# Correlation weights folded ahead of the experts, and expert groups that overlap at their seams

### What is the reference?

```python
x = x + tanh(g_ffn[0]) * ffn(layernorm(x))          # 8 experts
#   ein = rows sorted to experts (8, 2560, 256)
#   h = relu(einsum('ecd,edf->ecf', ein, W1));  eout = einsum('ecf,efd->ecd', h, W2)
#   out = eout[flat] (or the row itself, if over capacity) * factor
x = x + tanh(g_xattn[1]) * correlation_attention(layernorm(x), ctx)
#   q = x @ Wq + bq;  k = ctx @ Wk + bk;  v = ctx @ Wv + bv
#   c = qf.real * kf.real - 1j * qf.imag * kf.imag,  qf = rfft(q), kf = rfft(k)
#   corr = irfft(c), mean over heads and channels -> top 9 delays -> weighted sum of delayed v
```

### What was edited?

The fold moves from the start of the combination stage into a block ahead of the experts' loop. There it shares the block with the transposing loads of the first group; its matrix and row parts are stored to device memory, and the combination loads them again. In the experts' loop the sums of two rows share a bank, so that two groups have banks of their own; the first two hidden chunks of the next group are issued between the last back products of this one, and ScalarE and VectorE split these two before they copy the sums out. The last two experts are peeled off the loop. In the combination four gathers, not eight, go ahead of the first power.

```diff
+def fold_correlation(nc, ctx, K, banks, sem, rows_turned):
...
+        @block.sync
+        def _(sp):
+            rows_turned(sp, 0, 0)
+
+        @block.scalar
+        def _(act):
+            for i, w in enumerate((K.Wq1, K.Wk1)):
+                act.dma_start(raw[:, i], w.rearrange("(c p) d -> p c d", p=P)).then_inc(loaded, 16)
+            for b, v in ((bq, K.bq1), (bk, K.bk1)):
+                act.dma_start(b[:, :], v.rearrange("(c p) -> p c", p=P), allow_slow_non_contiguous=True
+                              ).then_inc(loaded, 16)
+            act.wait_ge(made, 4)
+            act.dma_start(K.folded, gm[:, :, :]).then_inc(kept, 16)
+            act.wait_ge(parts, 6)
+            act.dma_start(K.fold_row.rearrange("i x -> (i x)").rearrange("(o y) -> o y", o=1),
+                          part[:, :, :].rearrange("o i x -> o (i x)")).then_inc(kept, 16)
+            act.wait_ge(kept, 32)
...
 def experts(nc, ctx, K):
...
-    yb = [psum(f"yb{s}") for s in range(SC)]
+    yb = [psum(f"yb{i}") for i in range(4)]
...
+    with ExitStack() as prep:
+        fold_correlation(nc, prep, K, yb, sem, rows_turned)
...
-        with eng.Fori(0, E // 2) as j:
+        with eng.Fori(0, E // 2 - 1) as j:
             for i in range(2 * ng):
                 yield 2 * ng * j + i, i, j
+        j = E // 2 - 1
+        for i in range(2 * ng):
+            yield 2 * ng * j + i, i, j
+
+    def out_of(p, s):
+        return yb[2 * p + s // 2][:, s % 2 * D:(s % 2 + 1) * D]
...
+            begin(0, 0)
+            for f in range(2):
+                hidden(0, 0, 0, f)
             for q, i, j in groups(pe):
                 ep, p = i // ng, i % 2
-                if i % ng == 0:
-                    pe.wait_ge(wsplit, 2 * (2 * j + ep) + 2)
-                pe.wait_ge(rl[p], 64 * (ng * j + i // 2 + 1))
-                for f in range(FC + 2):
-                    if f < FC:
-                        hidden(q, ep, p, f)
-                    if f >= 2:
-                        back(q, ep, f - 2)
+                for f in range(2, FC):
+                    hidden(q, ep, p, f)
+                    back(q, ep, p, f - 2)
+                if not last(q, E * ng, 1):
+                    begin(i + 1, j)
+                for f in range(2):
+                    if not last(q, E * ng, 1):
+                        hidden(q + 1, (i + 1) // ng % 2, (i + 1) % 2, f)
+                    back(q, ep, p, FC - 2 + f)
...
             for q, i, j in groups(act):
...
+                for f in range(2, FC):
+                    high_part(q, f)
+                if not last(q, E * ng, 1):
+                    for f in range(2):
+                        high_part(q + 1, f)
                 act.wait_ge(used, RING + (q + 1) * FC)
                 act.wait_ge(stored, 16 * q + 16)
-                for s in range(0, SC, 2):
-                    cp = act.activation(ys[:, s, :], yb[s][:, 0:D], ACT.Copy)
-                cp.then_inc(ysa, 1)
-                act.wait_ge(ysa, q + 2)
-                act.wait_ge(ysd, q + 2)
+                act.activation(ys[:, 0:2, :].rearrange("p s d -> p (s d)"), yb[i % 2 * 2][:, :], ACT.Copy
+                               ).then_inc(ysa, 1)
+                act.wait_ge(ysa, q + 3)
+                act.wait_ge(ysd, q + 3)
...
 def combine_and_correlate(nc, ctx, K):
...
-    with ExitStack() as prep, nc.Block() as block:
...
+            sp.dma_start(dft[:, :], K.dft).then_inc(w_loaded, 16)
+            sp.dma_start(gm[:, :, :], K.folded).then_inc(w_loaded, 16)
+            sp.dma_start(brow[:, :], K.fold_row).then_inc(w_loaded, 16)
...
-            for r in range(AHEAD):
+            for r in range(AHEAD // 2):
                 gather(r, r, r // 2)
             deviations(0, 0)
+            for r in range(AHEAD // 2, AHEAD):
+                gather(r, r, r // 2)
```

More of the change, by code:

```diff
@@ L1188, in _, with sb @@
             dve.wait_ge(wsplit, 2)
+def fold_correlation(nc, ctx, K, banks, sem, rows_turned):
+    DX = D + 1
+    def sb(name, shape, dt=F32):
+        return ctx.enter_context(nc.sbuf_tensor("d_" + name, shape, dt))
+    raw, wT = sb("fold_raw", [P, 2, DC, D]), sb("fold_wT", [P, 2, DC, D])
+    bq, bk = sb("fold_bq", [P, DC]), sb("fold_bk", [P, DC])
+    gm = sb("fold_gm", [P, DC, DX])
+    rest, part = sb("fold_rest", [1, 3, DX]), sb("fold_part", [1, 3, DX], BF16)
+    loaded, turned, copied, multiplied, parts, made, kept = (sem("fold_" + x) for x in (
+        "loaded", "turned", "copied", "multiplied", "parts", "made", "kept"))
+    with nc.Block() as block:
+        @block.sync
[14 more added lines that the diff above has]
+            act.wait_ge(kept, 32)
+        @block.tensor
+        def _(pe):
+            pe.wait_ge(loaded, 64)
+            for i in range(2):
+                mm = transpose_square(pe, banks[i], raw[:, i], K.ident)
+            mm.then_inc(turned, 1)
+            pe.wait_ge(copied, 1)
+            for m in range(DC):
+                for c in range(DC):
+                    pe.matmul(banks[2 + m][:, 0:D], wT[:, 0, c, m * P:(m + 1) * P], wT[:, 1, c, :],
+                              start=c == 0, stop=c == DC - 1)
+                for c in range(DC):
+                    pe.matmul(banks[2 + m][:, D:DX], wT[:, 0, c, m * P:(m + 1) * P], bk[:, c:c + 1],
+                              start=c == 0, stop=c == DC - 1)
+            for c in range(DC):
+                pe.matmul(banks[0][0:1, 0:D], bq[:, c:c + 1], wT[:, 1, c, :], start=c == 0, stop=c == DC - 1)
+            for c in range(DC):
+                mm = pe.matmul(banks[0][0:1, D:DX], bq[:, c:c + 1], bk[:, c:c + 1], start=c == 0, stop=c == DC - 1)
+            mm.then_inc(multiplied, 1)
+        @block.vector
+        def _(dve):
+            dve.wait_ge(turned, 1)
+            for i in range(2):
+                ins = dve.tensor_copy(wT[:, i].rearrange("p c d -> p (c d)"), banks[i][:, :])
+            ins.then_inc(copied, 1)
+            dve.wait_ge(multiplied, 1)
+            for m in range(DC):
+                dve.tensor_copy(gm[:, m, 0:D], banks[2 + m][:, 0:D]).then_inc(made, 1)
+                dve.tensor_copy(gm[:, m, D:DX], banks[2 + m][:, D:DX]).then_inc(made, 1)
+            dve.tensor_scalar(rest[:, 0, :], banks[0][0:1, 0:DX], float(P), None, ALU.mult).then_inc(parts, 1)
+            for i in range(3):
+                dve.wait_ge(parts, 2 * i + 1)
+                dve.tensor_copy(part[:, i, :], rest[:, i, :]).then_inc(parts, 1)
+                if i < 2:
+                    dve.wait_ge(parts, 2 * i + 2)
+                    dve.tensor_tensor(rest[:, i + 1, :], rest[:, i, :], part[:, i, :], ALU.subtract
+                                      ).then_inc(parts, 1)
@@ L1209, in experts @@
     tT = sb("tT", [P, 2, 2, DC, G], BF16)
-    hT = sb("hT", [P, RING, 2, G], BF16)
-    ys = sb("ys", [P, SC, D])
     hb = [psum(f"hb{i}") for i in range(2)]
-    yb = [psum(f"yb{s}") for s in range(SC)]
+    yb = [psum(f"yb{i}") for i in range(4)]
     wl, wc, wsplit = sem("w_loaded"), sem("w_high"), sem("w_split")
@@ L1217, in experts, with rows_turned @@
         "h_mm", "h_high", "h_low", "h_used", "y_dve", "y_act", "stored"))
+    def rows_turned(sp, q, p):
+        for part in range(2):
+            for c in range(DC):
+                at = part * D + c * P
+                sp.dma_start(tT[:, p, part, c, :], K.parts[bass.ds(q * G, G), at:at + P], transpose=True
+                             ).then_inc(rl[p], 16)
+    with ExitStack() as prep:
+        fold_correlation(nc, prep, K, yb, sem, rows_turned)
+    hT = sb("hT", [P, RING, 2, G], BF16)
+    ys = sb("ys", [P, SC, D])
     def groups(eng):
-        with eng.Fori(0, E // 2) as j:
+        with eng.Fori(0, E // 2 - 1) as j:
             for i in range(2 * ng):
                 yield 2 * ng * j + i, i, j
+        j = E // 2 - 1
[3 more added lines that the diff above has]
+        return yb[2 * p + s // 2][:, s % 2 * D:(s % 2 + 1) * D]
     with nc.Block() as block:
@@ L1228, in _ @@
         def _(sp):
[L1229 to L1237, removed]
+            rows_turned(sp, 1, 1)
             with sp.Fori(1, E * ng // 2) as k:
@@ L1240, in _ @@
                     sp.wait_ge(hmm, (2 * k + p - 1) * FC)
-                    rows_turned(2 * k + p, p)
+                    rows_turned(sp, 2 * k + p, p)
         @block.gpsimd
@@ L1277, in hidden, with back @@
                 mm.then_inc(hmm, 1)
-            def back(q, ep, f):
+            def back(q, ep, p, f):
                 pe.wait_ge(hl, q * FC + f + 3)
@@ L1285, in back @@
                     for hp, wp in ((0, 0), (0, 1), (1, 0)):
-                        mm = pe.matmul(yb[s][:, 0:D], hT[:, f % RING, hp, s * P:(s + 1) * P],
+                        mm = pe.matmul(out_of(p, s), hT[:, f % RING, hp, s * P:(s + 1) * P],
                                        w2[:, ep, wp, f * D:(f + 1) * D],
-                                       start=f == 0 and hp == 0 and wp == 0, stop=f == FC - 1 and hp == 1)
```

(56 more changed lines are left out.)

### What did one profiled run look like?

One profiled execution on the slowest core, in us unless ns is written; L12 is line 12 of the kernel. 1 busy time (PEld: TensorE's weight loads), 2 busy tenths in 40 slices (PEclk: granted clock), 3 DMA queues, 4 the chain that ended last, 5 costly groups with the idle time before them and its releaser, 6 DMA issues. The chain is left out here.

```text
span 3375.4 us, 93347 instructions
## 1 busy us (share of the span) xinstructions
PE 2957.9 (88%) x29326; PEld 2104.2 (62%) x29326; DVE 2268.5 (67%) x4966; ACT 1762.4 (52%) x3413; POOL 1089.5 (32%) x2118
## 2 busy tenths in 40 slices
PE   3999999999999610599999999987997979999998
PEld 2777777777777410366666666656885865555554
DVE  3888888888888687222222222226885768999997
ACT  1666666666666345222222222224553338888886
POOL 3233333333333167310111001006774902333333
PEclk8999999999999855799999999998998999999999
DMA  3555555555555132322222221113442652232332
GB/s 96 143 146 146 146 146 146 146 146 146 146 148 149 39 123 97 105 63 56 71 76 76 51 76 53 49 45 99 123 122 80 164 137 79 86 92 88 86 88 63
DMA packets 429024, 348.79 MB, mean 103 GB/s; under 512 B 197459, under 2 KB 404310, under 8 KB 428886
## 3 DMA queue, kind: packets, MB, share of 16 engines
q1 hardware_dynamic: 356342, 244.19, 28.2%
q10 hardware_dynamic: 56448, 54.54, 4.8%
q0 software_dynamic: 16096, 48.25, 4.5%
HBM read 164.73 MB, written 142.77 MB: 91 GB/s over the span
## 5 line engine op out<-in xcount | busy, mean ns | idle before, releaser
L1274 PE MATMUL d_hb<-d_tT,d_w 128*128 128x512 bf16 x1920 | 464.0, 381 | 140.8 <-DMA d_tT<-parts 108.7
L1332 DVE SCALAR_TENSOR_TENSOR d_hT<-d_hb,d_hT 128x512 bf16<-128x512 f32 x320 | 220.9, 692 | 538.1 <-ACT d_hT L1312 538.1
L1312 ACT ACTIVATE d_hT<-d_hb 128x512 bf16<-128x512 f32 x320 | 190.8, 597 | 544.4 <-PE d_hb L1274 543.6
L1286 PE MATMUL d_yb<-d_w,d_hT 128*128 128x256 bf16 x3840 | 458.4, 273 | 0.0
L1286 PEld LDWEIGHTS d_yb<-d_w,d_hT 128*128 128x128 bf16 x3840 | 375.8, 98 | 94.7
L1274 PEld LDWEIGHTS d_hb<-d_tT,d_w 128*128 128x128 bf16 x1920 | 185.2, 98 | 330.0 <-issue 121.2
L786 DVE TENSOR_REDUCE a_negm<-a_s 128x8 f32<-128x1024 f32 x256 | 312.2, 1219 | 97.2 <-PE a_s L531 96.9
L687 ACT ACTIVATE a_pT<-a_st,a_maddT 128x1024 f32<-128x1024 f32 x256 | 285.1, 1114 | 2.8 <-PE a_st L545 1.6
L1948 PE MATMUL h_bank<-h_xT,h_wf 128*128 128x512 bf16 x1024 | 265.3, 382 | 15.8 <-DMA h_xT<-parts 15.8
L1960 PE MATMUL h_bank<-h_wp,h_hT 128*128 128x256 bf16 x2048 | 265.1, 273 | 0.7 <-DVE h_hT L2169 0.7
L1960 PEld LDWEIGHTS h_bank<-h_wp,h_hT 128*128 128x128 bf16 x2048 | 200.3, 98 | 78.1 <-DVE h_hT L2169 1.0
(11 more groups left out here) (293 smaller groups left out, 6275.2 us busy)
## 6 DMA issues: line engine op xcount, KB each, us to landing
stacked<-a_stg SPq DMA_DIRECT2D x256, 128.0 KB
a_qst<-stacked SPq DMA_DIRECT2D x128, 192.0 KB
a_kst<-stacked SPq DMA_DIRECT2D x128, 192.0 KB
parts<-a_zeros SPq DMA_DIRECT2D x128, 160.0 KB
eout<-d_ys ACTq DMA_DIRECT2D x40, 512.0 KB
xres<-x SPq DMA_DIRECT2D x128, 128.0 KB, 2.1
a_cin<-ctx SPq DMA_DIRECT2D x128, 128.0 KB, 2.8
stacked<-a_stg ACTq DMA_DIRECT2D x128, 128.0 KB
```

The source lines that it names most:

```text
L1274: mm = pe.matmul(bank[:, 0:G], w1[:, ep, wp, c * FF + f * P:c * FF + (f + 1) * P], tT[:, p, tp, c, :], start=k == 0, stop=k == 5)
L1286: mm = pe.matmul(yb[s][:, 0:D], hT[:, f % RING, hp, s * P:(s + 1) * P], w2[:, ep, wp, f * D:(f + 1) * D], start=f == 0 and hp == 0 and wp ...
L1312: act.activation(hT[:, f % RING, 0, :], hb[f % 2][:, 0:G], ACT.Relu).then_inc(hh, 1)
L1332: dve.scalar_tensor_tensor(hT[:, f % RING, 1, :], hb[f % 2][:, 0:G], 0.0, hT[:, f % RING, 0, :], ALU.max, ALU.subtract).then_inc(hl, 1)
```

### How fast was the old version?

| What | Value |
|---|---|
| Time, median of three | 3376.48 us (3372.85 to 3376.53) |
| Profiled execution: time, span | 3377.03 us, 3375.4 us |
| TensorE matmul busy | 2957.9 us (88%) |
| VectorE, ScalarE, GpSimd busy | 2268.5, 1762.4, 1089.5 us |
| Granted TensorE clock, 1395 to 2260 us | 1.00 |
| TensorE busy, 1395 to 2260 us | 832.93 of 865 us |
| TensorE busy, 2260 to 2290 us | 9.89 of 30 us |
| TensorE busy, 2290 to 2530 us | 229.33 of 240 us |

### What happened to the run time?

The edit saved 1.5% of the run time.

The kernel after takes 3326.16 us (median of four runs, 3321.56 to 3326.93), the kernel before 3374.66 us beside it: 48.5 us less, a ratio of 0.9854 with a 95% interval of 0.9837 to 0.9871. The profiled execution has a span of 3325.3 us.

A forecast was written before the change was run, and what follows sets the result against it. The prediction took TensorE to bound the kernel in the experts' stage. Its terms, -24 + 15 - 21.5 - 2 = -32.5 us, gave 3344 us, with a range of 3336 to 3352 us.

The forecast's parts named there:

- the size of the seams: Experts' stage: two hidden chunks of the next group between the last back products save about 24 us for 39 seams.
- 7.1 us of "issue": Experts' stage: TensorE's idle time ended by issue between groups, 7.1 us, ascribed to the loop's jumps and left out.
- The 15: Ahead of the experts: the fold at its new place starts them near 1400 instead of 1385, +15 us.
- The 21.5: Start of the combination: with the whole fold gone, the gathers' block starts about 21.5 us sooner.
- the 2 us forecast: Combination: behind four gathers, not eight, the first power comes up to 3 us sooner, of which 2 are counted.
- The prediction's way of becoming slower: Ahead of the experts: stores and barriers take 60 us, not 20; about 3384 us; slower given chance 0.03.

### Why was the prediction right in kind and too small?

The main cause of the measured 48.5 us is the experts' stage: its groups now run into each other. With that alone (the last two experts peeled off the loop with it), and the fold and the gathers as before, the kernel took 3337.2 us against 3377.3, 40.1 us less; with the fold alone moved it took 10.1 us less. The two together give 50.2 us, within the scatter of the measured 48.5 (by the interval, 43.5 to 55.0 us).

The step that failed was the size of the seams. A seam is the passage from one group of expert rows to the next, 39 in all; at three of them the experts' loop of before jumped back to its start. A hidden chunk, an eighth of a group's inner width, goes from TensorE's matmuls through ScalarE's Relu (its high half) and VectorE (its low half) back to TensorE. The prediction took 24 us for the seams, from 25.0 us that TensorE idled until VectorE's first low half, and left out 7.1 us of "issue" as the jumps', although the change takes one of the three jumps away. From the first hidden weights to the last copy the stage shrank by 37.7 us. Two things were missed.

- The idle time shown before a matmul is less than the seam loses. Group after group the distance was 21.57 us on average where no jump lay between, and 20.84 us where TensorE never waits: 0.73 us in each of 36 seams, 26.1 us. The idle column shows some 20 us for them (25.0 us less 1.76, 1.88 and 1.41 at the jumps), and 0.46 us at a seam whose third chunk came 0.6 us late.
- The seams with a jump belong to the change too. They were 25.4 to 26.6 us apart and lost 14.9 us, of which the issue column showed 7.1. At the first of them TensorE came back after 2.4 us and then waited another 1.8 us for the low half of a chunk that ScalarE took up only 4.45 us after its last store. At the third, TensorE's granted clock also fell, to 0.71 from 2043.6 to 2049.5 us, after a stand of 2.29 us. After the change two hidden chunks are in hand when the engines jump, and the last two experts are straight code: 22.65, 22.69 and 20.76 us, a loss of 3.6 us.

Where the ordinary seam's loss came from was settled by putting TensorE alone back in its old order, with ScalarE and VectorE still splitting the first two chunks before they copy the sums: it fell from 0.73 to 0.29 us. So roughly 0.44 us of it was ScalarE's way through the copies and the store to the first Relu, and 0.29 us the chain itself, matmul to Relu to low half, for which two chunks of work are too little. That way was long only in the looped form: with the experts' loop written out and the old order kept, the copies stood ahead of the Relu too, and the seam lost 0.31 us. So writing the loop out took 28 us off this stage with no reordering at all, but the kernel became 13 us slower elsewhere. Only TensorE's own reordering removes the second part, and it shelters the jumps: at the first of them ScalarE was away from its store to its next Relu for 4.45 us before and 4.40 us after, and TensorE stood for 4.2 and 1.7 us. With TensorE's old order put back the jumps lost 23.7 us and the kernel took 3353.8 us; this is more than the missing shelter, since ScalarE was away for 7.0 us there and TensorE's granted clock fell to 0.62 and 0.50 behind its two stands at the first jump.

The fold was forecast at 15 us more ahead of the experts and 21.5 us less ahead of the gathers; it was 12.2 and 21.7 in the trace, and 14.0 and 21.5 with the fold moved alone. The 15 was a little high, since the row parts' store was issued at 1393.19 and the experts' weights came 1.9 us later, where 5 us had been taken. The 21.5 came out, though the rows named for it give 23.3 us from the fold's first load to the first gather (2266.96 to 2290.23), and the prediction does not say what it took off.

With four gathers ahead of the first power (the layer norm's reciprocal deviation) in place of eight, the first normalised row came 2.5 us sooner behind the first gather than in the kernel before, near the 2 us forecast, but none of it reached the end. With eight gathers ahead again the last power of that stage came 279.6 us behind the first gather, with four 280.0 us. Counting a lead at the start of a stage as a gain was wrong in kind, though small.

The prediction's way of becoming slower, stores and barriers of 60 us ahead of the experts, did not come about: load, fold, store and block's end took 20.5 us together.

### What carries over to other kernels?

Size a seam by the distance between like events, a group's copy to the next group's copy, against the distance where nothing waits; the idle column of a pipelined engine gives too little, and a wait for an engine that is itself held up at a loop's jump stands in it under that engine (1.76 us under VectorE at the first jump here). Work of the next group put between the last steps of this one shelters from both, so its gain is larger than the wait that it was made for. A stage that starts 2.5 us sooner in its first row may end at the same time, and that is to be read at the stage's end.

### What did the runs show of the hardware beyond that?

A loop's jump has no fixed price. Across the same two passes of the experts' loop it cost 1.8 us in one build and 4.0 us in another with the same experts' loop. The first 4.0 us are a stand of 2.15 us and then a lower clock: the granted clock was 0.60 over the next 4.3 us, a mean of TensorE's two levels (1.00 is 2.4 GHz, 0.50 is 1.2 GHz), and six hidden and twelve back matmuls took 4.28 us in place of 2.62. In the build where the jump cost 1.8 us TensorE stood for 1.35 us and the clock stayed at 1.00. A stand alone did not settle it, as the kernel before kept 1.00 behind stands of 2.43 and 2.39 us. In the last stage, whose source was the same throughout, the distance at a pass was an ordinary 17.8 to 18.0 us in the kernel before, and 25.1 to 26.6 us at six passes once the experts' loop, four stages earlier, was written out. There VectorE stood six times for "issue", 28.8 us in all, and the stage grew by 45.6 us, so that the kernel with fewer jumps was 13 us slower.

The Trainium skill's page Runtime: NRT & Kernel Launch (Instruction fetch mechanics) says that a taken branch to code outside a small window must wait for a fetch, and that this is one reason why kernels prefer full unrolling where possible. The traces agree with the first part only as far as engines stand at jumps with no wait that the profile shows: TensorE 1.2 to 3.2 us in the experts' loops of the kernels here, VectorE up to 4.9 us in the last stage; that they stand for a fetch, no row here shows. The second part did not hold for this kernel, which took 3390.6 us with the experts' loop written out and 3377.3 us without. Why the loop of the last stage lost its cheap jump in that build was not tried, and stays open.
